# Sampled exponentials from two 16-step tables, with both stationary products on VectorE

## What was changed

The wave of 256 samples is now the product of two complex tables of 16 steps each, `coarse` (steps of 16) and `fine` (steps of 1), for all 128 heads. Both are made in `tables`: 32 exponentials and four sines on ScalarE, two index products and two amplitude products on GpSimd, the reduction to a part of a turn and two amplitude products on VectorE. In `generate` VectorE multiplies the tables out (`wav`, `cross`), makes both stationary products for all four parts at once (`wp`, `pr`) and does both additions. GpSimd has nothing to do there, and ScalarE copies samples only, one block late where it was two. The loads of the first two blocks move to `tables`; the weight `up` is loaded into the buffer `wf` once the squares of the two halves of `w_org` have been summed.

```diff
@@ tables, SyncE
-            sp.dma_start(uf[:, :, :], up.rearrange("(c p) o -> p c o", p=P)).then_inc(up_loaded, 16)
+            sp.wait_ge(sums_ready, 2)
+            sp.dma_start(wf[:, :, :], up.rearrange("(c p) o -> p c o", p=P)).then_inc(up_loaded, 16)
...
@@ tables, GpSimd
+            for k in range(2):
+                nc.gpsimd.tensor_tensor(cyc[k][:, :, :], turns[:, :].unsqueeze(2).broadcast_to([P, H, FINE]),
+                                        steps[:, k].unsqueeze(1).broadcast_to([P, H, FINE]), ALU.mult)\
+                    .then_inc(cyc_ready, 1)
+            pool.wait_ge(waves_ready, 4)
+            for t in fine:
+                nc.gpsimd.tensor_tensor(t[:, :, :], t[:, :, :], amp[1], ALU.mult).then_inc(fine_done, 1)
...
@@ tables, ScalarE
+            for k in range(2):
+                for i in range(FINE):
+                    last = nc.scalar.activation(amp[k][:, :, i], zr[:, :], ACT.Exp, scale=steps[:, k, i:i + 1])
+                last.then_inc(waves_ready, 1)
...
+            for k in range(2):
+                act.wait_ge(frac_ready, k + 1)
+                nc.scalar.activation(cyc[k][:, :, :], cyc[k][:, :, :], ACT.Sin, scale=TURN)
+                nc.scalar.activation(away[k][:, :, :], away[k][:, :, :], ACT.Sin, scale=-TURN, bias=quarter[:, :])\
+                    .then_inc(waves_ready, 1)
...
-            for k, (t, arrived) in enumerate(((wf, w_loaded), (df, down_loaded), (uf, up_loaded))):
+            for k, (dst, src, arrived) in enumerate(((flat_w, flat_w, w_loaded), (flat_w, flat_half, half_loaded),
+                                                     (flat_d, flat_d, down_loaded), (flat_w, flat_w, up_loaded))):
...
@@ tables, VectorE
+            for k in range(2):
+                dve.wait_ge(cyc_ready, k + 1)
+                if k == 0:
+                    ts(turned, cyc[0][:, :, :], ROUND, -ROUND, ALU.add, ALU.add)
+                    dve.drain()
+                    V.tensor_tensor(cyc[0][:, :, :], cyc[0][:, :, :], turned, ALU.subtract)
+                else:
...
+                ts(away[k][:, :, :].bitcast(I32), cyc[k][:, :, :].bitcast(I32), 0x7FFFFFFF, None, ALU.bitwise_and)
+                dve.drain().then_inc(frac_ready, 1)
...
+            dve.wait_ge(waves_ready, 3)
+            for t in coarse:
+                V.tensor_tensor(t[:, :, :], t[:, :, :], amp[0], ALU.mult)
@@ generate, SyncE
-                    store(r, u, -2)
+                    store(r, u, -1)
@@ generate, GpSimd: all of it
-                for a in range(PARTS):
-                    nc.gpsimd.tensor_tensor(pr[:, :, a % 2, a // 2], wb[:, u], factor(s2, r, u, a), ALU.mult)\
-                        .then_inc(pr_ready, 1)
-                nc.gpsimd.tensor_tensor(ang[:, u], ang[:, u], whole[:, :, :], ALU.subtract).then_inc(part_ready, 1)
@@ generate, ScalarE
-                for j in range(HB):
-                    last = nc.scalar.activation(amp[:, u, j], pos[:, :], ACT.Exp, scale=zrb[:, u, j:j + 1])
-                last.then_inc(exp_done, 1)
-                if has(r, u, -2):
-                    copies(r, u, -2)
-                upto(act, part_ready, r, u, 0)
-                nc.scalar.activation(ang[:, u], ang[:, u], ACT.Sin, scale=TURN).then_inc(sin_done, 1)
+                if has(r, u, -1):
+                    copies(r, u, -1)
@@ generate, VectorE: angles, wave and stationary become
+            def body(r, u):
+                rows = rows_of(r, u)
+                dve.drain()
+                upto(dve, k_done, r, u, -2, 2)
+                x = [t[:, rows, :].unsqueeze(3).broadcast_to([P, HB, FINE, FINE]) for t in coarse]
+                y = [t[:, rows, :].unsqueeze(2).broadcast_to([P, HB, FINE, FINE]) for t in fine]
+                V.tensor_tensor(wav[:, u].rearrange("p h (j i) -> p h j i", i=FINE), x[0], y[0], ALU.mult)
+                V.tensor_tensor(cross[:, :, :].rearrange("p h (j i) -> p h j i", i=FINE), x[1], y[1], ALU.mult)
+                dve.wait_ge(w_loaded[u], 32 * (r + 1) if isinstance(r, int) else r * 32 + 32)
+                V.tensor_tensor(wp[:, u], wa[:, u].unsqueeze(2).broadcast_to([P, HB, PARTS, N]),
+                                s1[:, rows, :].unsqueeze(3).broadcast_to([P, HB, PARTS, N]), ALU.mult)
+                V.tensor_tensor(pr[:, :, :, :], wb[:, u].unsqueeze(2).broadcast_to([P, HB, PARTS, N]),
+                                s2[:, rows, :].unsqueeze(3).broadcast_to([P, HB, PARTS, N]), ALU.mult)
                 dve.drain()
+                V.tensor_tensor(wav[:, u], wav[:, u], cross[:, :, :], ALU.add).then_inc(wave_ready, 1)
+                V.tensor_tensor(wp[:, u], wp[:, u], pr[:, :, :, :], ALU.add).then_inc(wp_ready, 1)
```

More of the change, by code:

```diff
@@ L46 @@
 PART = L // PARTS
+FINE = 16
 E, R, KEY = 8, 64, 128
@@ L68, with part_of_slot @@
 GROW, SIGN, PHASE, SHIFT = range(4)
+def part_of_slot(k):
+    return 2 * (k % 2) + k // 2
 def split16(a):
@@ L110, in vit_tower, with sbe @@
         scale = sb("scale", [P, 4])
[L111 to L116, removed]
         half = sb("half", [P, WH, L])
         half_loaded = ctx.enter_context(nc.semaphore("half_loaded"))
-        tables(nc, locals())
-        generate(nc, locals())
+        with ExitStack() as early:
+            def sbe(name, shape, dt=F32):
+                return early.enter_context(nc.sbuf_tensor(name, shape, dt))
+            s1 = sbe("s1", [P, H, PARTS])
+            s2 = sbe("s2", [P, H, PARTS])
+            coarse = [sbe(f"coarse{i}", [P, H, FINE]) for i in range(2)]
+            fine = [sbe(f"fine{i}", [P, H, FINE]) for i in range(2)]
+            wa = sbe("wa", [P, 2, HB, N])
+            wb = sbe("wb", [P, 2, HB, N])
+            side = sbe("side", [P, SHIFT + PARTS])
+            waves_loaded = [early.enter_context(nc.semaphore(f"waves_loaded{u}")) for u in range(2)]
+            tables(nc, locals())
+            generate(nc, locals())
         tower(nc, locals())
@@ L128, in tables @@
     half, half_loaded = v["half"], v["half_loaded"]
-    zr, turns, s1, s2, pos, side = (v[k] for k in ("zr", "turns", "s1", "s2", "pos", "side"))
+    s1, s2, coarse, fine, side = (v[k] for k in ("s1", "s2", "coarse", "fine", "side"))
+    wre, wim, wa, wb, waves_loaded = (v[k] for k in ("wre", "wim", "wa", "wb", "waves_loaded"))
     w_chunks = v["w_org"].rearrange("(c p) o -> p c o", p=P)
@@ L137, in sem @@
             return ctx.enter_context(nc.semaphore(name))
-        wf = sb("wf", [P, IC, L])
+        wf = sb("wf", [P, WH, L])
         df = sb("df", [P, IC, ER])
-        uf = sb("uf", [P, RC, L])
         wqf = sb("wqf", [P, L])
@@ L144, in tables @@
         ones = sb("ones", [P, P])
-        sums = sb("sums", [P, 3])
+        sums = sb("sums", [P, 4])
         total = sb("total", [P, 3])
@@ L159, in tables @@
         ang = sb("ang", [P, 4 + 2 * PARTS, H])
-        whole = sb("whole", [P, 4 + 2 * PARTS, H])
         sn = sb("sn", [P, 4 + 2 * PARTS, H])
@@ L166, in tables @@
         prod = sb("prod", [P, 4, PARTS, H])
+        flat_prod = prod[:, :, :, :].rearrange("p a b h -> p (a b h)")
+        whole = flat_prod[:, 0:(4 + 2 * PARTS) * H].rearrange("p (a h) -> p a h", h=H)
+        turned = flat_prod.rearrange("p (h i) -> p h i", i=FINE)
+        zr = sb("zr", [P, H])
+        turns = sb("turns", [P, H])
+        steps = sb("steps", [P, 2, FINE])
+        cyc, away = (coarse[1], fine[0]), (coarse[0], fine[1])
+        amp = [v["d16"][:, i].rearrange("p c o -> p (c o)").bitcast(F32).rearrange("p (h i) -> p h i", i=FINE)
+               for i in range(2)]
+        quarter = sb("quarter", [P, 1])
         ps_kq = ctx.enter_context(nc.psum_tensor("ps_kq", [P, IC * E], F32))
@@ L182, in tables @@
         funcs_ready = sem("funcs_ready")
-        pos_ready = sem("pos_ready")
+        steps_made = sem("steps_made")
+        steps_ready = sem("steps_ready")
+        z_ready = sem("z_ready")
+        cyc_ready = sem("cyc_ready")
+        frac_ready = sem("frac_ready")
+        waves_ready = sem("waves_ready")
+        fine_done = sem("fine_done")
         block = ctx.enter_context(nc.Block())
@@ L190, in _ @@
             sp.dma_start(lamf[:, :], lam).then_inc(small_loaded, 16)
+            for u in range(2):
+                for w_s, src in ((wa, wre), (wb, wim)):
+                    sp.dma_start(w_s[:, u], src[:, u * HB:(u + 1) * HB, :]).then_inc(waves_loaded[u], 16)
             sp.dma_start(wqf[:, :], wq).then_inc(wq_loaded, 16)
             sp.dma_start(keysf[:, :], keys).then_inc(wq_loaded, 16)
-            sp.dma_start(wf[:, :, :], w_chunks).then_inc(w_loaded, 16)
+            sp.dma_start(wf[:, :, :], w_chunks[:, WH:IC]).then_inc(w_loaded, 16)
+            sp.dma_start(half[:, :, :], w_chunks[:, 0:WH]).then_inc(half_loaded, 16)
             sp.dma_start(df[:, :, :], down.rearrange("(c p) o -> p c o", p=P)).then_inc(down_loaded, 16)
-            sp.dma_start(uf[:, :, :], up.rearrange("(c p) o -> p c o", p=P)).then_inc(up_loaded, 16)
             sp.dma_start(ident[:, :], v["eye"]).then_inc(const_loaded, 16)
@@ L198, in _ @@
```

(144 more changed lines are left out.)

## The program it belongs to

```
P = dt_Lambda[..., None] * pos - P_max[..., None]          # pos = 0..1023, complex
K = einsum('chn,hnl->chl', Wc, exp(P)).real                # Wc = W * num / (den * Lambda), 64 x 128 x 64
h = K + attn(layernorm(K))                                 # autocorrelation, top 6 delays, weighted sum
h = h + ffn(layernorm(h))                                  # W_org product plus 8 gated low-rank products
```

## Where the time went without the edit

| what | value |
|---|---|
| median of three executions | 2247.89 us (2247.04 to 2249.88) |
| the profiled execution, its time by its span | 2246.1 us |
| TensorE busy, mean granted clock | 1949.2 us (87%), 0.952 |
| VectorE busy | 1935.8 us (86%) |
| GpSimd busy | 990.7 us (44%) |
| ScalarE busy | 782.1 us (35%) |
| HBM read, written | 262.35 MB, 134.22 MB |

### Its profile

One profiled execution on the slowest core, in us unless ns is written; L12 is line 12 of the kernel. 1 busy time (PEld: TensorE's weight loads), 2 busy tenths in 40 slices (PEclk: granted clock), 3 DMA queues, 4 the chain that ended last, 5 costly groups with the idle time before them and its releaser, 6 DMA issues.

```text
span 2246.1 us, 32902 instructions
## 1 busy us (share of the span) xinstructions
PE 1949.2 (87%) x10642; PEld 1129.2 (50%) x10642; DVE 1935.8 (86%) x3752; ACT 782.1 (35%) x1061; POOL 990.7 (44%) x987
## 2 busy tenths in 40 slices
PE   0544553799999999999999999999999999999998
PEld 0433442355555555555555555555555555555554
DVE  7999994888888888888888888888888888888884
ACT  5566663322333333333333223323333333233221
POOL 2555542444444444444444444444444444444431
PEclk9777776799999999999999999999999999999999
DMA  6244466555555555555555555555555555555542
GB/s 256 69 141 142 142 169 229 193 178 185 180 180 185 187 187 187 187 185 176 179 181 179 184 182 180 182 183 183 181 187 187 187 187 187 180 184 187 183 154 75
DMA packets 120583, 396.89 MB, mean 177 GB/s; under 512 B 12272, under 2 KB 12656, under 8 KB 120432
## 3 DMA queue, kind: packets, MB, share of 16 engines
q1 hardware_dynamic: 74480, 228.82, 28.3%
q0 software_dynamic: 46080, 167.79, 23.2%
HBM read 262.35 MB, written 134.22 MB: 177 GB/s over the span
## 4 chain that ended last, share of the span: by engine, by line
DVE 32%; PE 24%; DVEq 13%; issue 7%; POOL 4%; ACT 3%; DMA 2%; POOLq 0%; ACTq 0%
DVE x L1005 13%; PE acc L1082 8%; PE hps L1075 6%; PE fe L1099 3%; PE acc L1090 3%; DVEq L1007 3%; PE tr L1113 3%; DVE st L910 2%; POOL pw L804 2%; DVE x L934 2%; DVEq L912 2%; DVE foT L974 2%; DVEq L1048 2%; DVEq L941 2%; DMA gb<-k_twice,idx 2%
## 5 line engine op out<-in xcount | busy, mean ns | idle before, releaser
L1082 PE MATMUL acc<-w,xT 128*128 128x512 f16 x3072 | 693.8, 379 | 0.0
L1005 DVE SCALAR_TENSOR_TENSOR x<-gb,wfac,x 128x1024 f32<-128x1024 f32 x320 | 525.5, 1642 | 23.9 <-DMA gb<-k_twice,idx 9.9
L1082 PEld LDWEIGHTS acc<-w,xT 128*128 128x128 f16 x3072 | 301.1, 99 | 319.9
L786 POOL DMA_INDIRECT gb<-k_twice,idx x320 | 309.2, 966 | 154.2 <-issue 154.2
L1075 PE MATMUL hps<-d,xT 128*128 128x512 f16 x1536 | 345.5, 382 | 10.3 <-DVE xT L1045 10.3
L1090 PE MATMUL acc<-u,hT 128*128 128x512 f16 x1536 | 352.2, 379 | 1.0 <-DVE u L1018 1.0
L578 PE MATMUL ps_k<-wav,wp 128*128 128x256 f32 x512 | 149.7, 463 | 158.4 <-ACT kst L498 109.6
L1075 PEld LDWEIGHTS hps<-d,xT 128*128 128x128 f16 x1536 | 145.7, 98 | 205.7 <-DVE xT L1045 34.5
L1090 PEld LDWEIGHTS acc<-u,hT 128*128 128x128 f16 x1536 | 150.0, 98 | 155.5 <-issue 1.3
L578 PEld LDWEIGHTS ps_k<-wav,wp 128*128 128x128 f32 x512 | 120.7, 239 | 187.1 <-ACT kst L498 114.4
L882 ACT ACTIVATE x2n<-x,n 128x1024 f32<-128x1024 f32 x64 | 79.4, 1241 | 383.8 <-POOL n L816 383.8
(11 more groups left out here) (173 smaller groups left out, 2843.1 us busy)
## 6 DMA issues: line engine op xcount, KB each, us to landing
k_twice<-kt SPq DMA_DIRECT2D x128, 512.0 KB, 3.5
k_rows<-kst SPq DMA_DIRECT2D x64, 512.0 KB, 6.2
kt<-k_rows SPq DMA_DIRECT2D x64, 512.0 KB, 3.2
kb<-k_rows SPq DMA_DIRECT2D x64, 512.0 KB, 6.4
out<-x SPq DMA_DIRECT2D x64, 512.0 KB
gb<-k_twice,idx POOLq DMA_INDIRECT x320, 7.1
wf<-in_w_org SPq DMA_DIRECT2D x1, 4096.0 KB, 14.1
half<-in_w_org SPq DMA_DIRECT2D x2, 2048.0 KB, 17.7
```

The source lines that it names most:

```text
L786: G.indirect_dma_start(gb[:, s], None, twice[(u + 1) % 2], bass.IndirectOffsetOnAxis(ap=idx[:, s:s + 1], axis=0)).then_inc(gathered[s], 16)
L1005: last = stt(x2[:, t], gb[:, s], wf[:, t, s:s + 1], x2[:, t], ALU.mult, ALU.add)
L1082: m = mm(acc[:, o], x[:, a, c], w16[:, b, c, o * 512:(o + 1) * 512], start=c == 0 and (a, b) == (0, 0), stop=False, skip_group_check=True)
```

## Expected

VectorE was taken to bound the row stage. Fifteen blocks giving 76 us, plus 3 in the first block, minus 17 for longer tables, made 62 us, so 2186 us, between 2175 and 2201.

## Measured

Run time went down by 1.8%.

The kernel takes 2208.0 us (2205.26 to 2210.01 over four executions) beside 2248.89 us for the kernel before. The ratio is 0.9815, with an interval of 0.9801 to 0.9829: it is faster by about 41 us, where 62 were forecast and 2175 us to 2201 us was the range. The gain is clear of the noise, but at 1.85% it is under the 2% from which a kernel counts as faster here; by that measure the two are the same, which the forecast had given a chance of 0.02.

What follows compares the result with a forecast made beforehand.

Steps and rivals of the forecast that it cites:

- the tail: From the last products of the row stage to the next stage; claimed to stay as it was.
- VectorE sets the pace of the row stage and hardly stops in it: Row stage before the change: VectorE bounds each block, 18.54 us from one sum into `wp` to the next, hardly stopping.
- GpSimd slows the products there: Row stage: four 128x512 products take 6.81 us while GpSimd works; a 128x2048 sum of as many elements takes 2.29 us.
- A block of 13.5 us: Row stage after: six VectorE passes at 2.2 us plus drains, against 18.54 us; 76 us gained over fifteen blocks.
- The first block, 3 us shorter because its loads come earlier: First block of the row stage: some 3 us gained from its earlier loads.
- The stores come near but do not limit: Row stage: stores and the last copy make a loop of about 12 to 13 us, the next limit, not reached.
- Rows of 16 elements with a repeated operand could halve the rate: Two table products per block: 4.4 us more, 17.9 us a block, about 2255 us with longer tables; slower given 0.03.
- The longer table stage, estimated at 17 us: Before the blocks: GpSimd's four passes, ScalarE's exponentials and sines, eight more VectorE passes and the later `up` load cost 17 us.
- The last stage stays as it was: Stage after the row stage: the forecast's sum has no term for it.

## Afterwards

### Why the time fell, and by less than forecast

The main cause of the 41 us: in a block of the row stage VectorE was stopped by GpSimd, and the change took GpSimd out of it. Before, a block took 18.54 us, of which VectorE's own operations at their undisturbed times were 11.2; the rest, 7.3 us, were stops. Eight angle operations took 5.53 us beside GpSimd's products and 2.67 without them, and four products took 6.81 us beside GpSimd's subtraction and 2.49 without it. After, VectorE does more, 13.2 us in six passes of 2.2, but nothing stops it, and a block takes 13.70. With only the two GpSimd jobs of the old kernel moved to VectorE, and no new tables, a block took 16.00 us and the kernel 2214.5 us, which is 33 of the 41 us; the last stage began 40.3 us earlier than before, where the whole change made it 46.3. So the tables added 6 us to that: 2.3 us less in each of 16 blocks, against 29.9 us more ahead of the first. With one product of the new kernel put back on GpSimd a block took 14.96 us.

The forecast was 62 us. The profiled executions differ by 37.9, 24 less: the table stage took 12.9 us more than estimated, the last stage 8.4 us more than before, and the blocks gave 3.7 us less; the tail gave 0.7 more.

Point by point, as the forecast had it:

- VectorE sets the pace of the row stage and hardly stops in it. The first half is right. The second took the record of busy time for work: 7.3 of the 18.54 us of a block were stops, shown as busy.
- GpSimd slows the products there. Right in effect, but the time of four together, 6.81 us, was all that was read. It was one product that stood for 5.0 us and three that took 0.68. Read so, it would have been seen that an operation which began during a GpSimd pass did not end until the pass had.
- A block of 13.5 us. Measured 13.70. Fifteen blocks gave 72.3 us where 76 were forecast.
- The first block, 3 us shorter because its loads come earlier. It gave 3.2, but by luck: VectorE had not waited for a load there before. Stops made that block long, four products of 1.5 us each instead of 0.68 and a sum of 6.42 us instead of 2.29.
- The stores come near but do not limit. Right: the copies waited 131 us in all for stores between 90 and 280 us, and VectorE waited for none of it.
- Rows of 16 elements with a repeated operand could halve the rate. They did not: 2.29 us, the same as plain passes.
- The longer table stage, estimated at 17 us. This is the step that failed: it took 29.9. The estimate named four GpSimd passes and eight more passes of VectorE and gave no sum; 17 us is about what eight passes of VectorE at 2.2 us make by themselves, so nothing was left in it for GpSimd's four. In the blocks of the old kernel the two had not overlapped. VectorE stood for 15.5 us behind these passes: 7.0 at a pair of operations that need 0.35, then 4.3 and 4.2 at operations of 0.42. The other 14 us were VectorE's own: 11.5 for bringing the angles to a part of a turn, 3.8 of which fell into a wait that had been there before, 4.4 for the products of the coarse table (nine passes in all, not eight), 1.5 because the factors are now written with a stride (1.07 us for each of four where 0.68 had been). With the four passes moved to VectorE the first block started 6.8 us earlier and the kernel took 2198.5 us.
- The last stage stays as it was, so it stood in the sum at nothing. Its code did stay, its time did not: 1903.3 us against 1894.9 in the two profiled executions. About 3.3 us is a pause of 0.11 us in each of some thirty iterations, ahead of one small VectorE operation. It left that operation when 38 small fills ahead of the stage moved VectorE's program along, and two steps (one iteration) took 57.10 us again instead of 57.22; before it was 57.11. The rest is longer waits for gathered rows, as the two pages' lines for the weighted sum show (the last field: idle time before it, and its releaser), before and then after:

```profile
L1005 DVE SCALAR_TENSOR_TENSOR x<-gb,wfac,x 128x1024 f32<-128x1024 f32 x320 | 525.5, 1642 | 23.9 <-DMA gb<-k_twice,idx 9.9
```

```profile
L995 DVE SCALAR_TENSOR_TENSOR x<-gb,wfac,x 128x1024 f32<-128x1024 f32 x320 | 525.5, 1642 | 28.8 <-DMA gb<-k_twice,idx 14.9
```

Waits for the gathers rose by 5.0 us, from 9.9 to 14.9. In the traces of the four kernels that were run beside these two they were 7.7, 11.3, 10.2 and 11.1 us, so this part looks like variation from run to run and not like a cost of the change; that was not tested by itself.

The Trainium skill, "SBUF — State Buffer", section "Who interferes with whom", says that GpSimd shares a pair of ports with VectorE, that an instruction of VectorE with two inputs in SBUF contends with one of GpSimd that reads SBUF, as does one in a mode that uses both pairs, and that the one that issues first has the pair for its whole instruction while the other "fully blocks". The traces agree: with one product put back on GpSimd, a VectorE pass of 2.29 us that began 0.03 us after a GpSimd pass of 3.62 took 5.73. They agree on the order too: in the kernel before, a VectorE product that began 0.16 us ahead of a GpSimd pass kept its 2.29 us, and the GpSimd pass showed 6.49, where two such passes of the new table stage took 9.26 together.

### What to carry to other kernels

A GpSimd pass that reads and writes SBUF was not free beside a busy VectorE in these kernels: a pass of 3.62 us cost VectorE 3.4, and four passes of 16.6 us in all cost it 15.5. So count its time as VectorE's, and compare it with what VectorE would need for the same work (here 3.6 to 4.6 us against 2.2). In the profile, ask for the shortest, median and longest time of a group before using its mean; a few very long ones among short ones can be a stop, and the operation that runs beside them on another engine is the first to suspect; moving it away settles it. Apply a rule that explains the old stage to the new stage as well, before summing.

### What the runs showed of the hardware

- The stop does not need two tiles: the `ang` operations that stood 7.33 us behind two index products read one tile and constants, and the angle operations of the old block, which took 5.53 us for eight instead of 2.67, read one tile and two columns of scalars.
- A GpSimd product of 128x2048 takes 3.62 to 3.69 us where its operands are repeated ones (an index table and the angles, or a weight and its factor) and 4.6 us where both are full tiles (9.26 us for two). VectorE takes 2.29 us for any of them.
- An operation of VectorE that is stopped is shown as busy, not as idle: 7.33 us for two operations of 128x128. The busy share of VectorE (98% in a block of the old row stage, 18.13 of 18.54 us) holds the stops.
- A change far ahead in a program brought a pause of 0.11 us into each iteration of the loop behind it, some 3 us in all, and 38 more operations ahead of the loop took it from that place again. The Trainium skill, "Runtime: NRT & Kernel Launch", section "Instruction fetch mechanics", says that an engine fetches its program in blocks while it executes, and that crossing a block's boundary is mostly hidden. That the pause goes with the place agrees with it; that fetching causes it no run here shows.
